# Two banks in turn for the late query stacks, and pairs of maxima between stacks in layer 1

## What was changed

In layer 0 the stacks of pairs 3 to 7 go into banks 0 and 1 in turn instead of bank 1 alone, and stack `p` waits until copy `p - 2` is done, no longer `p - 1`. In layer 1 the stacks use banks 0 and 2 instead of 0 and 1, and the loop places two maxima between two stacks instead of one; the wait for the last copy, and the dummy matmuls beside the maxima, begin at the thirteenth maximum instead of the eighth. The three dummy matmuls ahead of layer 1 move from bank 2 to bank 1, and `two_maxima` takes the layer as an argument.

```diff
--- before.py
+++ after.py
@@ -769,10 +769,10 @@
                     stack(0, 2, 1)
                     stack_shift(layer, 0)
                     for p in range(3, PAIRS):
-                        stack(0, p, 1)
+                        stack(0, p, (p + 1) % 2)
                 else:
                     for p in range(PAIRS):
-                        stack(1, p, p % 2)
+                        stack(1, p, p % 2 * 2)
                     stack_shift(layer, 0)
                 for h in range(H):
                     head(layer, h)
@@ -1659,36 +1659,36 @@
                 stack_queries(0, 0, 0)
                 turn_output_weights()
                 pe.wait_ge(q_stacked, 1)
-                two_maxima(0, 0)
+                two_maxima(0, 0, 0)
                 join_value_weights(0)
-                two_maxima(0, 2)
+                two_maxima(0, 0, 2)
                 join_value_weights(1)
-                two_maxima(0, 4)
+                two_maxima(0, 0, 4)
                 turn_rows()
-                two_maxima(0, 6)
+                two_maxima(0, 0, 6)
                 turn_out_weights()
-                two_maxima(0, 8)
+                two_maxima(0, 0, 8)
                 join_weights(0)
-                two_maxima(0, 10)
+                two_maxima(0, 0, 10)
                 join_weights(1)
-                two_maxima(0, 12)
+                two_maxima(0, 0, 12)
                 pe.wait_ge(xo_sb, 3)
                 stack_queries(0, 1, 2)
-                two_maxima(0, 14)
+                two_maxima(0, 0, 14)
                 stack_queries(0, 2, 1)
-                two_maxima(1, 0)
-
-            def two_maxima(head, k):
+                two_maxima(0, 1, 0)
+
+            def two_maxima(layer, head, k, aside=0):
                 for i in range(2):
-                    maxima(0, head, k + i)
+                    maxima(layer, head, k + i, aside=aside)
 
             def later_maxima():
 
                 for p in range(3, PAIRS):
                     if 2 * p - 4 < AHEAD:
-                        two_maxima(1, 2 * p - 4)
-                    pe.wait_ge(q_stacked, p)
-                    stack_queries(0, p, 1)
+                        two_maxima(0, 1, 2 * p - 4)
+                    pe.wait_ge(q_stacked, p - 1)
+                    stack_queries(0, p, (p + 1) % 2)
                 pe.wait_ge(q_stacked, PAIRS)
 
             def attention(layer):
@@ -1696,23 +1696,22 @@
                 if layer == 0:
                     first_maxima()
                 else:
-                    busy(2, 3)
+                    busy(1, 3)
                     stack_queries(1, 0, 0)
-                    stack_queries(1, 1, 1)
+                    stack_queries(1, 1, 2)
                     pe.wait_ge(q_stacked, PAIRS + 1)
-                    for k in range(NMAX):
-                        if k == 1:
+                    for j in range(PAIRS):
+                        if j == 0:
 
                             pe.wait_ge(q_split, 2 * DC)
-                        if k == PAIRS - 1:
+                        if j == PAIRS - 2:
 
                             pe.wait_ge(q_stacked, 2 * PAIRS)
-                        maxima(1, 0, k, aside=ASIDE if k >= PAIRS - 1 else 0)
-                        if 2 + k < PAIRS:
-                            pe.wait_ge(q_stacked, PAIRS + k + 1)
-                            stack_queries(1, 2 + k, k % 2)
-                    maxima(1, 1, 0, aside=ASIDE)
-                    maxima(1, 1, 1, aside=ASIDE)
+                        two_maxima(1, 0, 2 * j, aside=ASIDE if j >= PAIRS - 2 else 0)
+                        if 2 + j < PAIRS:
+                            pe.wait_ge(q_stacked, PAIRS + j + 1)
+                            stack_queries(1, 2 + j, j % 2 * 2)
+                    two_maxima(1, 1, 0, aside=ASIDE)
                 pe.wait_ge(q_split, DC * (layer + 1))
                 pe.wait_ge(q_stacked, PAIRS * layer + 2)
                 busy(7, 1)
```

## What the kernel has to compute

```
q = (layernorm(x) @ Wq)      # 256 queries x 16 heads
k = (ctx @ Wk)               # 4096 keys x 16 heads
v = (ctx @ Wv)
attn = softmax(q k^T / 4)    # per head: 256 x 4096
x = x + (attn @ v) @ Wo + bo
```

## Where the time went without the edit

| | before |
|---|---|
| time, median of 3 runs | 662.2 us |
| profiled execution: time / span | 660.6 / 658.9 us |
| TensorE (PE) busy | 634.5 us, 96% of the span |
| VectorE (DVE) busy | 504.3 us, 77% |
| ScalarE (ACT) busy | 412.5 us, 63% |
| mean granted clock of TensorE | 0.984 |
| share of PE in the chain that ended last | 88% |

### Its profile

The page is one execution under the profiler, slowest core; times in us unless marked ns, Lnnn a source line. Parts: engine busy times, 40 slices in busy tenths (PEclk is TensorE's granted clock), DMA queues, the critical chain, the costliest instruction groups (busy, mean ns, idle before and its releaser), DMA issues.

```text
span 658.9 us, 15202 instructions
## 1 busy us (share of the span) xinstructions
PE 634.5 (96%) x5985; PEld 441.9 (67%) x5985; DVE 504.3 (77%) x999; ACT 412.5 (63%) x787; POOL 49.7 (8%) x96
## 2 busy tenths in 40 slices
PE   7999999899999999998999999999999989999997
PEld 6888887555555555545667655555555466789997
DVE  4565677789999999905548999999999055877884
ACT  3323322378998999882422898889989722356562
POOL 3000000000010011000000010000100700000000
PEclk9999999989999999998999999999999998899999
DMA  7485587522333436894000233423420020115520
GB/s 231 157 299 197 210 280 203 100 49 60 88 83 64 98 73 132 175 286 93 0 1 1 49 84 64 99 60 86 89 58 2 21 77 1 58 50 181 191 96 16
DMA packets 40024, 68.57 MB, mean 104 GB/s; under 512 B 12176, under 2 KB 23064, under 8 KB 36888
## 3 DMA queue, kind: packets, MB, share of 16 engines
q1 hardware_dynamic: 39960, 67.68, 38.2%
HBM read 50.50 MB, written 17.04 MB: 102 GB/s over the span
## 4 chain that ended last, share of the span: by engine, by line
PE 88%; DVE 6%; ACT 4%; issue 1%; POOL 0%; DVEq 0%; POOLq 0%
PE psum L1349 85%; ACT pbuf L712 2%; DVE mx L1057 1%; PE psum L1377 1%; ACT qst L755 1%; DVE stats L921 1%; DVE x L1130 1%; PE psum L1586 0%; PE psum L1412 0%; DVE arena L1207 0%; DVE w_rows L1280 0%; DVE y L950 0%; DVE pbuf L1167 0%; DVE f_w L1263 0%; ACT hT L657 0%
## 5 line engine op out<-in xcount | busy, mean ns | idle before, releaser
L1057 DVE TENSOR_REDUCE mx<-psum 128x1 f32<-128x512 f32 x512 | 317.0, 683 | 16.6 <-PE psum L1349 16.1
L712 ACT ACTIVATE pbuf<-psum 128x512 f32<-128x512 f32 x512 | 272.1, 606 | 36.0 <-PE psum L1349 27.6
L1349 PEld LDWEIGHTS psum<-qst,kst 50*128 50x128 f32 x1024 | 137.3, 186 | 89.1 <-ACT pbuf L712 68.5
L1349 PE MATMUL psum<-kst,qst 50*128 50x256 f32 x1024 | 194.4, 309 | 0.4 <-ACT qst L755 0.4
L1349 PE MATMUL psum<-qst,kst 50*128 50x256 f32 x1024 | 193.1, 311 | 1.7 <-ACT qst L755 0.7
L1349 PE MATMUL psum<-pbuf,vst 128*17 128x256 f32 x2048 | 149.1, 386 | 0.3
L1349 PEld LDWEIGHTS psum<-kst,qst 50*128 50x128 f32 x1024 | 138.3, 186 | 4.4 <-issue 1.5
L1349 PEld LDWEIGHTS psum<-pbuf,vst 128*17 128x17 f32 x2048 | 40.6, 96 | 39.9 <-ACT pbuf L712 1.7
L692 ACT ACTIVATE arena<-psum,zero_col 128x512 fp32r<-128x512 f32 x16 | 11.0, 690 | 43.6 <-PE psum L1349 43.6
L1349 PE MATMUL psum<-to_stack 128*128 128x512 f32 (+2 forms) x140 | 35.7, 384 | 0.5 <-ACT qst L755 0.2
L609 POOL COPY vst<-values 128x512 f32<-128x512 f32 x32 | 19.6, 613 | 215.8 <-PE psum L1349 113.9
(11 more groups left out here) (223 smaller groups left out, 838.4 us busy)
## 6 DMA issues: line engine op xcount, KB each, us to landing
k_parts<-arena SPq DMA_DIRECT2D x16, 1024.0 KB, 4.6
kst<-k_parts SPq DMA_DIRECT2D x64, 256.0 KB, 4.7
kst<-k_parts SPq DMA_DIRECT2D x64, 128.0 KB, 4.7
pbuf<-in_ctx SPq DMA_DIRECT2D x8, 512.0 KB, 5.2
expert_raw<-in_L_ffn_gate_w SPq DMA_DIRECT2D x4, 512.0 KB, 3.9
expert_raw<-in_L_ffn_up_w SPq DMA_DIRECT2D x4, 512.0 KB, 4.8
expert_raw<-in_L_ffn_down_w SPq DMA_DIRECT2D x4, 512.0 KB, 5.8
pbuf<-in_L_ffn_gate_w SPq DMA_DIRECT2D x4, 512.0 KB, 3.8
```

What stands on the lines that cost most here:

```text
L712: nc.scalar.activation(pbuf[:, g % NBUF, n % 2 * BANK:(n % 2 + 1) * BANK], ring_bank(place(layer, head, n)), ACT.Exp, scale=SCALE).then_in ...
L1057: nc.vector.tensor_reduce(mx[:, u % 2, slot:slot + 1], max_bank(k), AX.X, ALU.max).then_inc(max_part, 1)
L1349: return nc.tensor.matmul(o, lhsT, rhs, start=start, stop=stop, **k)
```

## On the chip

The changed kernel took 651.03 us, the median of 6 runs (650.84 to 655.56), beside 660.5 us for the kernel before (6 runs, 655.81 to 664.45). The profiled execution took 651.01 us with a span of 649.3 us, against 658.9 us before; the mean granted clock rose from 0.984 to 0.995.

A forecast was written before the change was run, and what follows sets the result against it. TensorE was taken to bound the kernel overall, but not the two changed stretches, held by the stack-copy chain (layer 0) and the maxima (layer 1). Sum: 662.2 - 1.2 - 1.6 - 2.0 = 657.4 us, range 654.5 to 660.8.

The forecast's parts named there:

- the three places where time would be gained: Layer 0's stacks ahead of the first score (1.2 us), layer 1's maxima (1.6 us), the granted clock in layer 0 (2.0 us).
- two matmuls more add about 0.23 us: Both layers' stacks: a second maximum per step adds 0.23 us (0.74 against 0.51) to 1.09 us, giving 1.32 us.
- Layer 1, 1.6 us forecast: Layer 1's maxima are the path; thirteenth maximum 8.7 us after the first instead of 10.3, 1.6 us less.
- the wait for the last copy, for which the sum had 0.8 us: Layer 1, before the thirteenth maximum: about 0.8 us for the last copy, added to 6 x 1.32 us.
- the 8.7 us of the sum: Layer 1, first to thirteenth maximum after the change: 6 x 1.32 plus about 0.8 us, 8.7 us.
- Layer 0's chain, 1.2 us forecast: Layer 0, fourth to eighth stack: three steps of 1.32 and one of 0.5, 4.4 us instead of 5.64.
- The clock in layer 0, 2.0 us taken: Layer 0, after the first score: no fall of the granted clock to 0.50, worth up to 2.45 us, taken as 2.0.
- The ceiling of 2.45 us: Layer 0's slow-clock stretch: it can't shrink below VectorE's 4.35 us of work, so at most 2.45 us gained.
- this fall probably doesn't come: Layer 0: denser stacks leave about 0.8 us idle instead of 1.6, so the 6.8 us at 0.50 probably doesn't come.
- The feared second fall in layer 1: Layer 1: the new wait for the last copy, with fewer dummy matmuls, brings a clock fall costing 3.4 us; total 662.8 us.

## Looking back

### Why the prediction was wrong

The prediction had the direction and the three places where time would be gained, but about half the size: 4.8 us (662.2 to 657.4) where 9.5 us came by the medians of the first runs (660.5 to 651.03) and 8.6 us by those of later ones (659.57 to 651.0). The forecast lies 6.4 us above the measured time. By the profiled pair 1.9 us of this are the two chains ahead of the scores, 1.0 us the clock in layer 0, and 1.9 us stages that the change does not touch; another 1.7 us is the kernel before itself, whose median was 662.2 us in three runs and 660.5 us in six.

**The main cause.** The two shorter chains ahead of the scores (stacks of queries and their copies, in layer 1 with the row maxima between them) are worth 4.7 us, which is the profiled pair's 1.77 us in layer 0 and 2.95 us in layer 1. The fastest runs agree: 655.41 us before and 650.42 us after, 5.0 us apart, both at a mean granted clock of 0.995. The rest goes with the clock: 4.9 us of the profiled pair lie outside the two chains, 2.97 of them directly behind the first score of layer 0, where the granted clock was 0.50 for 6.8 us before and 1.00 after.

**The step that failed: "two matmuls more add about 0.23 us".** The prediction took a step of one stack and two maxima as the 1.09 us with one maximum and two matmuls more, 1.32 us. It measured 1.11 us in both layers. Two consecutive maxima read different halves of the rows (partitions 0 to 49 and 64 to 113), and their matmuls run side by side: four take 0.51 us, as two did, and where each has a record of its own in the trace before, a dummy matmul on one half and a maximum's on the other started 0.01 us apart (359.23 and 359.24 us). With the sixteen maxima of layer 1's first head ordered so that each pair reads the same half, four took 0.74 us, the step grew to 1.33 us, which is the prediction's number, and layer 1's first exponential came 1.34 us later: the gain in layer 1 was then 1.61 us, as forecast. The kernel before put one maximum between two stacks and so never had two side by side there. The trace before held the evidence, and the prediction read only layer 1's rows. In layer 0 a pair of the first head reads one half and a pair of the second head both; TensorE's timeline there has four matmuls of each:

```profile
119.58 0.73 PE L1349 MATMUL psum<-kst,qst 50*128 50x256 f32 x4
...
120.91 0.51 PE L1349 MATMUL psum<-kst,qst 50*128 50x256 f32 x4
```

The Trainium skill, "TensorE: Matmul & The Clock Gate", section "Part 3: Packing small matmuls — row/col tiling", says that small matmuls on different row groups of the array run concurrently. By that rule, the trace agrees: 0.51 us against 0.74 us.

With this step alone put right the forecast would have been 655.5 us, inside its range of 654.5 to 660.8. A second step failed, a term that the sum put at nothing: other stages, where the clock falls too, gave 1.9 us more in the profiled pair, although the kernel before had a mean clock of 0.984 and its first three runs lay 4.8 us apart.

**Layer 1, 1.6 us forecast, 2.95 measured.** At 1.11 us for two maxima TensorE feeds VectorE faster than it reduces (9.87 us for 16, or 0.62 us each), so VectorE ran without a break, and its backlog also covered the wait for the last copy, for which the sum had 0.8 us: the thirteenth maximum came 7.4 us after the first, not the 8.7 us of the sum (10.3 before). With only layer 1 changed, first copy to first exponential took the same 16.19 us as in the whole change, against 19.14 before. The other banks and the later start of the dummy matmuls in layer 1 were not tested by themselves.

**Layer 0's chain, 1.2 us forecast, 1.77 measured.** That each late stack waited for the copy of the one bank held it, as forecast; the copies went from 1.41 to 1.11 us apart. The rest is the same wrong step size, three steps of 0.21 us less than summed.

**The clock in layer 0, 2.0 us taken, 2.97 in the profiled pair and 1.4 in others.** That the fall goes with TensorE's idle time in the chain is borne out. In the kernel before TensorE was busy for 2.00 of the 3.6 us ahead of the first score, and the granted clock then went to 0.50, which is 1.2 GHz, for 6.8 us. Dummy matmuls in that idle time, with the old waits and one bank, held the clock at 1.00, made the next stage 2.96 us shorter (9.97 to 7.01) and the kernel 0.9953 of the time (0.9924 to 0.9982). Putting back the old wait for the last two stacks alone brought a fall of 6.6 us and cost 4.3 us by the medians, with only 1.2 us of it in the chain. The ceiling of 2.45 us, from VectorE's busy time within the slow stretch, was too low, as it left out what VectorE idled around it: over the whole stage VectorE was busy for 6.94 of 9.97 us, which by the same reckoning allows 3.03. But "this fall probably doesn't come" was too strong: of four profiles with the changed layer 0, one had no fall and three had one of about 3.4 us, where that stage took 8.53 us instead of 7.00, a gain of 1.4 us. The Trainium skill, "TensorE: Matmul & The Clock Gate", section "A second HAM failure mode: psum-queue depth-cycling", tells of short, frequent idle times between groups of matmuls that make the clock drop; the trace of the kernel before agrees, with idle times of 0.24 to 0.68 us in the chain and the clock at 0.50 from 131.2 us.

What decides when the clock falls stays open. With only layer 1 changed, and layer 0 as before, it fell at 124.3 us and stayed down for 13.6 us; TensorE had been busy for 3.15 of the 3.6 us ahead. In the kernel before the same instructions were busy for the same 3.15 us, and the clock stayed at 1.00 for 6.9 us more. That longer fall cost layer 0 1.3 us, and with it the kernel with only layer 1 changed was 1.5 us faster by the medians and not 2.95.

**What the sum left out, and what stays open.** In the profiled pair 1.9 us more came from stages that the change does not touch. In the same 20 us of work the clock was 0.83 before (298 to 318 us) and 0.91 after (292 to 312 us). Executions of one kernel differ here by themselves: in 39 executions the kernel before ran from 655.4 to 664.3 us with a mean clock from 0.995 to 0.977, and in 16 the changed one fell into two groups, at 650.4 to 651.5 and 655.6 to 656.4 us, the second of which had a clock of 0.72 between 530 and 560 us in its profile. Whether the change makes those later falls rarer, or only moves the work against them, was not settled. The feared second fall in layer 1 did not come: TensorE's 0.68 us of idle time ahead of the thirteenth maximum is there, and the clock between 320 and 400 us was 1.00 in every profile with the changed layer 1.

### What to carry to other kernels

A chain of produce, copy, produce through one bank can cost twice: the wait, and, where TensorE idles between short bursts, a stretch at 1.2 GHz behind it that can be worth more than the wait; look at the granted clock behind the idle time and not only in it (here it fell 1.4 us after the first score). Before adding up matmul times, see which rows of the array neighbours use: two maxima on different halves cost as much as one here (0.51 us), so put such matmuls next to each other. Where executions scatter with the clock, compare the fastest runs at the same mean clock to see what the shorter path alone is worth (5.0 us here, against 8.6 to 9.5 by medians).

### What was unexpected of the hardware

- Matmuls of 50 rows on different halves of the array ran side by side: four in 0.51 us, against 0.74 us on the same half.
- Adding ten dummy matmuls of 512 columns made the kernel faster, by 3.2 us by the medians, although the chain they stand in grew by 0.27 us.
- The same instructions of layer 0 had falls of the clock of quite different lengths: none or 3.4 us with the new waits, and 6.8 or 13.6 us with the old ones. The longest began at 124.3 us, inside the chain of stacks, and made that chain itself 2.1 us longer (10.04 against 7.93).
